# Routing weights of three routed FFNs spread over partitions by DMA instead of by selection matmuls

## The diff under test

- The routing weights, already turned to one row per expert slot, are copied by ScalarE as 16 plain fp32 rows into `SCX`, stored by DMA to a scratch tensor in DRAM, and loaded back by one DMA per pair of experts, each row repeated over 64 partitions (256 KB a load), into three buffers in turn (`SPB`). There are 96 such loads and 12 stores. A load waits for the store of its chunk and for the use of the buffer three loads before.
- The selection matmuls, their matrix and its load are gone. All DMA is issued by SyncE in one order, weight loads and spreads mixed.
- Silu and Relu are written in place over the gate bank in PSUM, so the bank is held until the multiply that reads it. FFN 0 and 1: first weights times up bank, then times the gate bank, both for the same block. FFN 2 takes the freed spread bank and an up bank as third and fourth gate banks.
- In FFN 2 the low part of every fourth block moves from GpSimd to VectorE.
- The step that reads the turned weights (step 10) comes one block earlier in FFN 0 (after block 6) and two earlier in FFN 2 (after block 12). VectorE writes one more copy of the weights per chunk (four small ones in FFN 2).

```diff
@@ routing, VectorE step 9
+                whole = SC2[:, :, 2 * NH:3 * NH].rearrange("p t (e d) -> p t e d", d=D_)
+                for k in parts:
+                    i = nc.vector.tensor_copy(whole[:, k, :, 0] if D_ == 1 else whole[:, k.start, :, :], src_(k))
                 i.then_inc(weights_tok, 1)
@@ routing, ScalarE step 10
                 a.wait_ge(weights_t, r + 1)
+                if r:
+                    a.wait_ge(rows_stored, 16 * r)
+                rows = slice(2 * NH, 3 * NH)
+                nc.scalar.activation(SCX[rows, :], R[rows, :], ACT.Copy).then_inc(weights_row, 1)
                 nc.scalar.activation(SCT[:, bass.ds(c % 2 * CH, CH)], R[:, :], ACT.Copy)\
                     .then_inc(weights_sb, 1)
@@ buffers
-        SP2, Y2 = [SP[:, :], U[1]], [Y[:, :], U[0]]
+        G4, Y2 = [G[0], G[1], SP[:, :], U[1]], [Y[:, :], U[0]]
+        SPB = [buf[0], buf[1], SPX[:, :]]
+        def first_bank(f, n):
+            return G4[n % 4] if deep_of(f) else G[n % 2]
+        def spread_wait(eng, f, c, b):
+            g_ = spread_no(f, c, b)
+            eng.wait_ge(spread_loaded[g_ % 3], 16 * (g_ // 3 + 1))
+            return SPB[g_ % 3]
@@ positions of the routing steps
-            8: {0: (0, 4), 1: (1, 5), 2: (11, 2), 3: (6, 3, 7), 4: (8,), 6: (9,), 7: (10,)},
+            8: {0: (0, 4), 1: (1, 5), 2: (11, 2), 3: (6, 3, 7), 4: (8,), 5: (9,), 6: (10,)},
-            16: {0: (0,), 1: (4,), 2: (1,), 3: (5,), 4: (11,), 5: (6,), 7: (7,), 8: (8,), 9: (2,), 10: (9,), 11: (3,), 14: (10,)},
+            16: {0: (0,), 1: (4,), 2: (1,), 3: (5,), 4: (11,), 5: (6,), 7: (7,), 8: (8,), 9: (2,), 10: (9,), 11: (3,), 12: (10,)},
@@ TensorE, gate bank
-            if in_stage(f, c, b, 2):
-                pe.wait_ge(act_done, n - 1)
-            mm3(G[n % 2][:, :], wh(f.up, b * P), (chunk(XH, c, PAD), chunk(XL, c, PAD)), True, True)\
+            if deep_of(f):
+                if in_stage(f, c, b, 4):
+                    pe.wait_ge(h_ready, n - 3)
+                elif b >= 2:
+                    body_start(pe, f.tail, 0)
+            elif in_stage(f, c, b, 2):
+                pe.wait_ge(h_ready, n - 1)
+            mm3(first_bank(f, n)[:, :], wh(f.up, b * P), (chunk(XH, c, PAD), chunk(XL, c, PAD)), True, True)\
                 .then_inc(first_full, 1)
@@ TensorE, selection matmul
-                o = EXACT_AT["sel16"][0] + b // f.spread_every * P
-                nc.tensor.matmul(spread_bank(f, c, b), WE[:, o:o + P], SCT[:, bass.ds(c % 2 * CH, CH)],
-                                 start=True, stop=True).then_inc(spread_full, 1)
@@ ScalarE
-                nc.scalar.activation(act_out(f, n), G[n % 2][:, :], ACT.Silu).then_inc(act_done, 1)
+                nc.scalar.activation(bank_, bank_, ACT.Silu).then_inc(act_done, 1)
@@ VectorE
-                nc.vector.tensor_tensor(MO[n % 2], AO[n % 2], U[n % 2][:, :], ALU.mult).then_inc(mul_done, 1)
+                    other = spread_wait(v, f, c, b)
+                nc.vector.tensor_tensor(MO[n % 2], other, U[n % 2][:, :], ALU.mult).then_inc(mul_done, 1)
-                    nc.vector.tensor_tensor(hidden(f, n), src, spread_bank(f, c, b), ALU.mult).then_inc(h_ready, 1)
+                    other = MO[n % 2] if f.gate else spread_wait(v, f, c, b)
+                    nc.vector.tensor_tensor(hidden(f, n), other, first_bank(f, n)[:, :], ALU.mult).then_inc(h_ready, 1)
-                    late = lagged(f, c, b, 1)
-                    if len(late) > 1:
-                        weigh(*late.pop(0))
                     gate(c, b)
-                    for at_ in late:
-                        weigh(*at_)
-                else:
-                    weigh(c, b)
+                weigh(c, b)
+                for at_ in lagged(f, c, b, 3):
+                    if not low_on_pool(f, *at_) and block_no(f, *at_) < f.block0 + NC * f.blocks - 2:
+                        low(nc.vector, v, f, block_no(f, *at_))
@@ GpSimd
-            return c * f.blocks + b < NC * f.blocks - 2
+            k = c * f.blocks + b
+            return k < NC * f.blocks - 2 and not (f is FFN2 and k % 4 == 3)
@@ SyncE
+            def due(i, slot, b):
+                if i < STAGES:
+                    return True
+                freed, used = piece_at[i - STAGES], piece_at[i]
+                return (freed[0], freed[1] + 4) <= (slot, b) or used <= (slot, b + 2)
+            def spread(f, c, b):
+                g_ = spread_no(f, c, b)
+                if b == 0:
+                    r = f.router0 + c
+                    sp.wait_ge(weights_row, r + 1)
+                    sp.dma_start(rows_dram[r % 2 * NH:r % 2 * NH + NH, :], SCX[2 * NH:3 * NH, :]).then_inc(rows_stored, 16)
+                    sp.wait_ge(rows_stored, 16 * (r + 1))
+                if (c, b) == (0, 0) and f is FFN0:
+                    sp.wait_ge(made_high, 1)
+                    sp.wait_ge(made_ready, 1)
+                if (c, b) == (0, 0) and f is FFN1:
+                    sp.wait_ge(p_turned, NU)
+                if g_ >= 3:
+                    f2 = FFNS[(g_ - 3) // (8 * NC)]
+                    c2, s2 = divmod((g_ - 3) % (8 * NC), 8)
+                    n2 = block_no(f2, c2, s2 * f2.spread_every + f2.spread_every - 1)
+                    sp.wait_ge(h_ready if deep_of(f2) else mul_done, n2 + 1)
+                at_ = (f.router0 + c) % 2 * NH + 2 * (b // f.spread_every)
+                sp.dma_start(SPB[g_ % 3], bcast(rows_dram[at_:at_ + 2, :].unsqueeze(1), [2, P // 2, CH]))\
+                    .then_inc(spread_loaded[g_ % 3], 16)
```

More of the change, by code:

```diff
@@ L99, in pieces @@
         for name in names:
-            kind = "exact" if name in EXACT_AT else "split"
-            at, n = (EXACT_AT if kind == "exact" else SPLIT_AT)[name]
+            if name in EXACT_AT:
+                continue
+            kind = "split"
+            at, n = SPLIT_AT[name]
             for k in range(0, n, PIECE):
@@ L161, in build @@
         WL = sb("WL", [P, NSPLIT], F32R)
-        WE = sb("WE", [P, NEXACT], F32R)
+        SCX = sb("SCX", [P, CH])
+        SPX = sb("SPX", [P, CH])
         WR = sb("WR", [P, NRAW])
@@ L273, in build @@
         weights_sb = sem("weights_sb")
+        weights_row = sem("weights_row")
+        rows_stored = sem("rows_stored")
+        rows_dram = nc.dram_tensor("weight_rows", (2 * NH, CH), F32).ap()
         y_full = sem("y_full")
@@ L282, in build @@
         mul_done = sem("mul_done")
-        spread_full = sem("spread_full")
+        spread_loaded = [sem(f"spread_loaded{k}") for k in range(3)]
         act_done = sem("act_done")
@@ L810, in block_no @@
             return f.block0 + f.blocks * c + b
-        AO = [buf[0], buf[1]]
         MO = [buf[2], buf[3]]
@@ L818, in build, with spread_no @@
         MADE_H, MADE_L = (w_[:, _end - 2 * CH:_end] for w_ in (WH, WL))
-        AO4, HO4 = [buf[k] for k in range(4)], [buf[4 + k] for k in range(4)]
+        HO4 = [buf[4 + k] for k in range(4)]
         HI4 = [rbuf[0][:, :], rbuf[1][:, :], MADE_H[:, 0:CH], MADE_H[:, CH:2 * CH]]
         LO4 = [rbuf[2][:, :], rbuf[3][:, :], MADE_L[:, 0:CH], MADE_L[:, CH:2 * CH]]
-        SP2, Y2 = [SP[:, :], U[1]], [Y[:, :], U[0]]
+        G4, Y2 = [G[0], G[1], SP[:, :], U[1]], [Y[:, :], U[0]]
+        SPB = [buf[0], buf[1], SPX[:, :]]
         def deep_of(f):
             return f is FFN2
-        def act_out(f, n):
-            return AO4[n % 4] if deep_of(f) else AO[n % 2]
+        def first_bank(f, n):
+            return G4[n % 4] if deep_of(f) else G[n % 2]
+        def spread_no(f, c, b):
+            return f.spread0 + f.spread * c + b // f.spread_every
+        def spread_wait(eng, f, c, b):
+            g_ = spread_no(f, c, b)
+            eng.wait_ge(spread_loaded[g_ % 3], 16 * (g_ // 3 + 1))
+            return SPB[g_ % 3]
         def hidden(f, n):
@@ L838, in parts @@
             return (HI4[n % 4], LO4[n % 4]) if deep_of(f) else (rbuf[n % 2][:, :], rbuf[2 + n % 2][:, :])
-        def spread_bank(f, c, b):
-            return SP2[b // f.spread_every % 2] if deep_of(f) else SP[:, :]
         def sum_bank(f, c):
@@ L898, in ffn_weights @@
                     pe.wait_ge(piece_ready, READY_AT[name])
-            pe.wait_ge(piece_ready, READY_AT["sel16"])
             if f.experts == 8:
@@ L919, in ffn_activate @@
             a.wait_ge(first_full, n + 1)
-            if f.gate:
-                if in_stage(f, c, b, 2):
-                    a.wait_ge(mul_done, n - 1)
-                nc.scalar.activation(act_out(f, n), G[n % 2][:, :], ACT.Silu).then_inc(act_done, 1)
-            else:
[L925 to L928, removed]
+            bank_ = first_bank(f, n)[:, :]
+            if b == f.plain_block:
+                a.wait_ge(h_ready, n - 1)
+                nc.scalar.activation(MO[n % 2], bank_, ACT.Silu).then_inc(act_done, 1)
+            elif f.gate:
+                nc.scalar.activation(bank_, bank_, ACT.Silu).then_inc(act_done, 1)
+            else:
```

(79 more changed lines are left out.)

## The computation

```python
# FFN 0: 16 experts of 64, top 4 of softmax;  FFN 1: 16 experts of 64 plus a shared one, top 2 of sigmoid, times 2.5
logits = jnp.einsum('th,eh->te', x, gate_w)
topk_w, topk_idx = jax.lax.top_k(probs, TOP_K)
topk_w = topk_w / jnp.sum(topk_w, axis=-1, keepdims=True)
g = jnp.einsum('th,ehi->tei', x, w1)
u = jnp.einsum('th,ehi->tei', x, w3)
act = jax.nn.silu(g) * u
expert_out = jnp.einsum('tei,eih->teh', act, w2)
out = jnp.einsum('teh,te->th', expert_out, scores)
# FFN 2: 8 experts of 256, top 2 of softmax, no gate matrix
h = jax.nn.relu(jnp.einsum('nd,edh->enh', xf, W1) + b1[:, None, :])
y = jnp.einsum('enh,ehd->end', h, W2) + b2[:, None, :]
out = jnp.einsum('end,ne->nd', y, comb)
```

## Baseline

| what | value |
|---|---|
| time, median of 2 runs (lowest, highest) | 818.34 us (815.0, 821.68) |
| time of the profiled execution, its span | 819.51 us, 817.7 us |
| busy share: TensorE, VectorE, ScalarE, GpSimd | 88%, 76%, 65%, 47% |
| selection matmuls (L964) into the spread bank and an up bank | 80 and 16 |
| first and last of them start at | 49.4 us and 537.3 us |
| TensorE idle just before them, released by VectorE L1082 | 21.3 us, 25 times (whole span) |
| TensorE idle just before them, released by ScalarE SCT L556 | 3.3 us, 4 times |
| GpSimd low part (L1109), one | 1297 ns |
| VectorE multiply by the weights (L1082), one | 679 ns |
| ScalarE Silu (L923), Relu with bias (L927), one | 599 ns, 687 ns |

### One profiled run, no edit

How to read it: one execution, slowest core, us unless ns; L and a number is a source line. 1 busy time by engine, 2 the same in 40 slices (tenths; PEclk the granted TensorE clock), 3 DMA queues, 4 the chain that set the end, 5 groups by cost and what they waited for, 6 DMA issues and landing times.

```text
span 817.7 us, 12167 instructions
## 1 busy us (share of the span) xinstructions
PE 716.8 (88%) x4018; PEld 466.6 (57%) x4018; DVE 621.4 (76%) x1441; ACT 531.8 (65%) x834; POOL 380.9 (47%) x394
## 2 busy tenths in 40 slices
PE   3979899888888799999778999988889899997877
PEld 2758678555565477867656777753333333333666
DVE  6887876665666677787677789989988868886784
ACT  5355466757564665555536776776778867877675
POOL 6737765421522145554239977754323325521330
PEclk9999999958788799999869999999899989999999
DMA  4200000110101000000000000000000000000001
GB/s 143 80 13 18 14 16 14 42 28 14 40 1 34 1 2 1 1 1 1 0 14 26 1 2 0 1 1 1 0 1 1 1 0 1 1 1 1 2 0 53
DMA packets 9614, 11.67 MB, mean 14 GB/s; under 512 B 720, under 2 KB 5712, under 8 KB 9552
## 3 DMA queue, kind: packets, MB, share of 16 engines
q1 hardware_dynamic: 9552, 10.89, 4.7%
HBM read 9.84 MB, written 1.05 MB: 13 GB/s over the span
## 4 chain that ended last, share of the span: by engine, by line
PE 50%; DVE 20%; POOL 12%; ACT 10%; issue 8%; DMA 0%; DVEq 0%; ACTq 0%; POOLq 0%
POOL rbuf L1109 3%; PE y_bank L767 3%; PE up_banks L1417 3%; PE gate_banks L767 2%; PE y_bank L769 2%; PE y_bank L768 2%; PE gate_banks L769 2%; POOL WL L2350 2%; PE gate_banks L768 2%; PE up_banks L767 2%; PE gate_banks L1404 2%; POOL WL L1109 2%; PE up_banks L769 2%; PE up_banks L768 2%; PE route_bank L1881 2%
## 5 line engine op out<-in xcount | busy, mean ns | idle before, releaser
L1109 POOL TENSOR_TENSOR rbuf<-B,rbuf 128x512 fp32r<-128x512 f32 x96 | 124.3, 1297 | 80.8 <-ACT rbuf L1025 80.2
L1066 DVE TENSOR_TENSOR B<-B,up_banks 128x512 f32<-128x512 f32 x68 | 46.5, 684 | 39.3 <-PE up_banks L769 23.3
L923 ACT ACTIVATE B<-gate_banks 128x512 f32<-128x512 f32 x68 | 40.6, 599 | 52.4 <-PE gate_banks L769 51.2
L1082 DVE TENSOR_TENSOR B<-B,spread_bank 128x512 f32<-128x512 f32 x96 | 64.7, 679 | 10.2 <-ACT B L927 4.8
L1025 ACT ACTIVATE rbuf<-B 128x512 fp32r<-128x512 f32 x100 | 62.5, 625 | 13.5 <-DVE B L1082 10.5
L767 PE MATMUL gate_banks<-XH,WH 128*128 128x512 f32 x152 | 66.8, 439 | 0.0
L769 PE MATMUL gate_banks<-XH,WL 128*128 128x512 f32 x152 | 62.4, 410 | 0.0
L768 PE MATMUL gate_banks<-XL,WH 128*128 128x512 f32 x152 | 62.2, 409 | 0.0
L508 POOL TENSOR_SCALAR small<-small 128x4 f32<-128x4 f32 x32 | 8.1, 252 | 111.6 <-DVE small L398 111.2
L927 ACT ACTIVATE B<-gate_banks,WR 128x512 f32<-128x512 f32 x64 | 43.9, 687 | 21.2 <-PE gate_banks L769 20.7
L1939 ACT ACTIVATE B<-B,VEC 128x1024 f32<-128x1024 f32 x48 | 54.9, 1143 | 0.0
(11 more groups left out here) (381 smaller groups left out, 2182.9 us busy)
## 6 DMA issues: line engine op xcount, KB each, us to landing
STG<-in_w_split SPq DMA_DIRECT2D x27, 256.0 KB, 2.7
X<-in_x SPq DMA_DIRECT2D x4, 256.0 KB, 4.8
out<-X SPq DMA_DIRECT2D x4, 256.0 KB, 2.3
WR<-in_w_raw SPq DMA_DIRECT2D x1, 524.5 KB, 4.3
STG<-in_w_exact SPq DMA_DIRECT2D x2, 256.0 KB, 2.8
STG<-in_w_split SPq DMA_DIRECT2D x5, 64.0 KB, 1.9
STG<-in_w_split SPq DMA_DIRECT2D x1, 192.0 KB, 2.3
STG<-in_w_split SPq DMA_DIRECT2D x1, 128.0 KB, 2.1
```

The source lines that it names most:

```text
L923: nc.scalar.activation(act_out(f, n), G[n % 2][:, :], ACT.Silu).then_inc(act_done, 1)
L1066: nc.vector.tensor_tensor(MO[n % 2], AO[n % 2], U[n % 2][:, :], ALU.mult).then_inc(mul_done, 1)
L1082: nc.vector.tensor_tensor(hidden(f, n), src, spread_bank(f, c, b), ALU.mult).then_inc(h_ready, 1)
L1109: e_.tensor_tensor(lo, hidden(f, n), hi.bitcast(F32), ALU.subtract).then_inc(hl_ready, 1)
```

## Forecast, written ahead of the run

TensorE was taken as the bound: 818 us, less 23 for selection matmuls, plus 14 for round trips and 3 for low parts, gave 812; some 5 less for the spread bank gave 807 us, range 790 to 824.

## On the chip

Run time went up by 29.5%.

The changed kernel takes 1060.46 us (median; 1057.87 to 1070.14, 11 runs) against 819.78 us (10 runs) of the kernel before: a ratio of 1.295, with a 95% interval of 1.290 to 1.300. I had forecast 807 us with a range of 790 to 824. A few executions of any kernel here are a per cent or so slower than the rest; each ratio leaves those out and compares with the kernel before on the same chip, so it can differ a little from the quotient of two medians.

A forecast was written before the change was run, and what follows sets the result against it.

The forecast's parts named there:

- The step that failed: Within a chunk of the routed FFNs: a load per 2.1 us block, with three buffers, easily hides 2.7 us.
- The strongest slow case: 12 chunk starts: held gate banks, busy VectorE and SyncE's order make spreads 2.5 us late; 828 us; chance of slower 0.10.
- What TensorE saves: Routed FFNs: removing 96 selection matmuls, each taking 0.24 us of TensorE's stream, gains 23 us.
- the round trip: Chunk starts, DRAM store and load: FFN 0 5 us, FFN 2 3.5, FFN 1 2, later chunks 3.5; 14 us.
- My term of 5 us: Routed FFNs: some 5 us less because TensorE no longer waits in order for VectorE's release of the one spread bank.
- The low parts: FFN 2: moved low parts add about 10 us to VectorE and free 21 us of GpSimd; charged 3 us.

## Review

### Why the prediction was wrong

**Main cause.** Each 256 KB spread load moves at about 50 GB/s, one in 5.27 us, because its DRAM side has an outermost count of 2 and so only two of the 16 DMA engines work on it: the DMA share is 0.13, and each load leaves 2 packets under 512 B where a DMA with a count of 64 leaves 16. With each load split into two DMAs of 64 partitions, same bytes and same rows, the kernel takes 863.0 us and not 1060; with a count of 4, from rows stored twice, the DMA share is 0.25, loads come every 2.64 us where they queue, and the kernel takes 890.2 us. 197 of the 241 us are this. Before, FFN 0 went through a pair of rows in 97.5 / 32 = 3.0 us on average, FFN 1 in 2.9 and FFN 2 in 4.1; none gives a load its 5.27 us, so all three now run at the loads' pace, 32 x 5.27 = 169 us of their 180 to 189 us. While TensorE waits, its granted clock falls as well: 0.841 as a mean against 0.933, between its two levels of 1.2 and 2.4 GHz. The first of the three matmuls into a gate bank took 546 ns where it took 439, the other two 470 where they took 410.

**The step that failed.** I wrote that within a chunk a load per block of 2.1 us, with three buffers, "hides 2.7 us easily". The 2.7 us was the landing time of a weight load of equal size. That load has 128 rows as its outermost count on both sides; the spread load has 2 on its DRAM side and takes 7.5 us alone and 5.27 us in a stream. Bytes were equal, the shape was not, and three buffers hide a latency but not a rate. The strongest slow case that I named, late spreads at 12 chunk starts and 828 us, did not contain it. (Two readings beside it were off and changed nothing: a block took 3.0 us on average in FFN 0 and 2.9 in FFN 1, not 2.1, and VectorE, "over 90% busy" in that case, was at 82, 75 and 88% in the three stretches of the profile before.)

**What TensorE saves.** This step failed too. Removing 96 selection matmuls of 0.24 us was to give 23 us, and my sum without the round trip comes to 793 us. The matmuls are gone, yet with all loads but one left out the kernel takes 842.7 us, 3.4% above the kernel before and not below it. The matmuls' time is taken back by waits of TensorE in order: for VectorE's routing step 26.2 us (5.4 before), for GpSimd's low parts 17.6 us (5.6 before), and a late start of FFN 0, where VectorE waits 10.6 us for the one load. FFN 1, whose routing steps did not move, shows it alone: its 32 matmuls were worth 7.7 us and it became 0.8 us shorter (92.4 against 93.2 us), while these two waits of TensorE came to 8.8 us there, against 1.0 before. FFN 0 became 15 us longer and FFN 2 8 us.

My term of 5 us, won back from the order of the one spread bank, was not isolated by a run. In the kernel before, TensorE's matmuls wait 8.1 us in all for VectorE to free that bank (in FFN 2 also an up bank); the 21.3 us in the table before add the rows of the weight loads, which count the same idle time again. Those waits are gone, and holding a gate bank until VectorE's second multiply cost one wait of 6.2 us in their place, behind the one load. So the trace does not show the held banks as the reason for the loss.

**The round trip.** I counted 14 us for all chunk starts. With the loads on all engines, each as two DMAs, VectorE still waits 36.4 us for them, 6.7, 7.2 and 5.9 us at the three stage starts (I had 5, 2 and 3.5) and 16.6 us at the later ones (I had 3.5), and the kernel takes 20 us more than with one load. The mechanism was right and the sizes were too small. Putting the routing steps back to their old places made this wait longer by 19 us and TensorE's wait for routing shorter by 12 us (26.1 to 14.5), for no change of time (864.1 us).

**The low parts.** I charged 3 us for the low parts of FFN 2 moved to VectorE. With them back on GpSimd, and the loads on all engines, the kernel took 862.6 us against 863.0: no difference that these runs resolve.

**What stays open.** The 23 us that remain with one load are not split by runs; some 4 us of them are that load, slow on its two engines. The earlier routing steps alone, put into the kernel before, cost 1.1%, about 9 us; how much of that acts in the changed kernel beside its other waits was not measured. No run put the banks or VectorE's order back.

### What to carry to other kernels

Price a DMA by the shape of its access patterns and not by its bytes: a landing time may be taken over only from a transfer whose outermost counts split alike, and the broadcast of two rows written as (2, 64, n) was a two-engine transfer here. When several stages of different work come out at the same time, divide by the number of loads in each; an even beat with the buffers full is a rate. And before a matmul is traded for a DMA, compare the distance of two starts (0.24 us) with the trip of the data it replaces, at each place where the rows have only just been made.

### What the runs showed of the hardware that was not expected

- A slow spread load also holds up what is issued behind it. SyncE's issue of a weight load takes 328 ns in the median of both kernels, and at the longest 5116 ns in the changed kernel but 1049 ns with each spread load as two DMAs; its landing takes up to 15.3 us against 6.1 us. From the trace of the changed kernel (duration in ns, minimum, median, maximum; then landing in us):

```profile
L2450 SPq DMA_DIRECT2D STG<-in_w_split x34: 327/328/5116, 3.3 to 629.6; - x34
DMA to landing us min/median/max: 1.8/2.8/15.3
```

- The same two lines with each load as two DMAs:

```profile
L2450 SPq DMA_DIRECT2D STG<-in_w_split x34: 327/328/1049, 3.3 to 470.5; - x34
DMA to landing us min/median/max: 1.8/2.7/6.1
```

- Two engines gave about 50 GB/s in a stream and four about 100 (one load every 5.27 and 2.64 us), 25 GB/s each. The Trainium skill, "DMA: Bandwidth & Descriptors", section "Specifications", has about 27 GiB/s per engine, which is 29 GB/s; this trace is some 14% below it.
- Reading one 2 KB row of DRAM 64 times in one DMA costs little: the halves of 128 KB land in 2.9 us, and the first pair of them, 256 KB, was in use 3.6 us after its first issue, where 256 KB of weights land in 2.7 us.
- The packets under 512 B fit one for each engine that works on a DMA: 2 for each load with an outermost count of 2 (1072 against 882 packets with 95 loads left out), 4 with a count of 4 (1264), 16 for each DMA with a count of 64 (3952).
